# Message passing with a residual layer norm: a two-bank prologue, ranges of 56 rows to a side, and a lag of six slots

## The chip, the cores and the metric

One core of one Trainium2 chip. The metric is the device time of one execution in microseconds (us), the median of several.

## The reference

50,000 edges join 100,000 nodes of 128 features; `dst` is sorted. Each edge takes its source row, multiplies it with 9 edge attributes in a tensor product of five terms, and adds the message to its destination node. The sum is added to `x` and each row is normalised.

```python
def layer(x, src, dst, edge_attr, w):
    msg = tensor_product(x[src], edge_attr, w)        # (50000, 128), five terms
    agg = segment_sum(msg, dst, num_segments=100000)  # dst is sorted
    return layernorm(x + agg / sqrt(10))              # over the 128 features
```

## The kernel before

The edges go in 98 slots of 512. GpSimd gathers the source rows (`xg`), TensorE transposes them and builds the coefficients (`c_ps`), VectorE forms the products (`prod`), TensorE applies the weights, and ScalarE copies the messages and stores them in order to `msg_scratch`. The nodes go in 98 blocks of 1024, in the same slots, `LAG` slots behind: SyncE loads for each of 8 groups of 128 nodes the message rows around its middle node (`win`; `WE` rows to a side), GpSimd turns their destinations into offsets (`dloc`), VectorE compares them into a 0/1 `mask`, TensorE sums by a matmul with it, and VectorE and ScalarE normalise and store. The prologue finds where each group's rows lie by a search over `dst`: TensorE picks rows into PSUM, VectorE and ScalarE count in them, and SyncE reads the counts as addresses. Every engine runs its slots in program order.

Of the kernel before, what the change touches and what calls it, by code (L numbers as in the profile page):

```python
# [24 lines left out]
CT = P // CN  # L25
WE = 64
NR = P if RT > 1 else WE
NP = OT * P // WN // 2
NO = 98
LAG = 7  # L30
WINS = 4
XB = 8
PE_TILES = 4
STORED = 1
ROW = P + 1
TERMS = 5
# [36 lines left out]
def build(nc, x, nodes_in, srcT, src_tail, dst, dstT, dst_tail, attrT, wall, cst, gsel, out, FORCE=0):  # L73

    ctx = ExitStack()
    with ctx:
# [44 lines left out]
        cut = sb("cut", [P, NB])  # L121
        less = sb("less", [P, DC])
        sign = sb("sign", [P, DC])
        inrow = sb("inrow", [P, NB])
# [41 lines left out]

        s_dz = sem("s_dz")
        s_tz = sem("s_tz")
        s_hz = sem("s_hz")
# [195 lines left out]

        def row_ps(odd):

            return agg_ps[0:NO, 0:OT // 2, :] if odd else agg_ps[0:NO, OT // 2:OT, :]

        def rows_pe(pe, pairs):  # L370


            for i in pairs:
                for odd in (True, False):
                    if odd and i == NP:
                        continue
                    if odd:
                        need(pe, s_cv, i)
                    else:
                        need(pe, s_ca, i)  # L380
                    pe.wait_ge(s_sel, 1)
                    pe.wait_ge(s_iota, 1)
                    nc.tensor.matmul(row_ps(odd).rearrange("p j f -> p (j f)")[:, 0:DC + 1],
                                     sel[0:DK, i if odd else NP + i, :], dhf[0:DK, :], start=True,
                                     stop=True).then_inc(s_gr, 1)

        def count_dve(dve, pairs):
            v = nc.vector
            dve.wait_ge(s_iota, 2)
            for i in pairs:  # L390
                dve.wait_ge(s_gr, 2 * i + 1)
                rows = row_ps(True).rearrange("p j f -> p (j f)")
                v.tensor_scalar(less[0:NO, :], rows[:, 0:DC], cut[0:NO, i:i + 1], 0.0, ALU.is_lt, ALU.add,
                                accum_out=inrow[0:NO, i:i + 1])
                v.tensor_copy(full[0:NO, i:i + 1], rows[:, DC:DC + 1]).then_inc(s_cv, 1)

        def count_act(act, pairs):

            act.wait_ge(s_iota, 2)
            for i in pairs:  # L400
                act.wait_ge(s_gr, 2 * i + 2 if i < NP else 2 * NP + 1)
                rows, c = row_ps(False).rearrange("p j f -> p (j f)"), NP + i
                nc.scalar.activation(sign[0:NO, :], rows[:, 0:DC], ACT.Sign, bias=cut[0:NO, c:c + 1], scale=-1.0,
                                     accum_out=inrow[0:NO, c:c + 1])
                nc.scalar.copy(full[0:NO, c:c + 1], rows[:, DC:DC + 1]).then_inc(s_ca, 1)

        def prologue_dve(dve):
# [3 lines left out]
            v.memset(src_tab[:, E_FULL * QT:NQ * QT], 0)  # L411
            v.memset(dst_tab[:, E_FULL * QT:NQ * QT], NO_NODE).then_inc(s_tz, 1)
            v.memset(gsel_sb[:, :], 0.0)
            v.memset(ht[:, :], 0.0).then_inc(s_hz, 1)
            v.memset(win[:, 0, 0, :], -1.0).then_inc(s_pad, 1)
            v.memset(eps_sb[:, :], EPS)
# [88 lines left out]
        def pool_slot(pool, q0, s, at, nodes):  # L505
            q = q0 + s
            o = q - LAG
            if nodes and 0 <= o + 1 < NO:

                hn, w, first = (o + 1) % 2, (o + 1) % WINS, (o + 1) * OT  # L510
                need(pool, s_mask, o)
                pool.wait_ge(s_iota, 4)
                pool.wait_ge(s_win[w], 16 * NP * ((o + 1) // WINS + 1))
                nc.gpsimd.tensor_tensor(dloc[0:NR, hn, :], win[0:NR, w, :, P], node_base[0:NR, first:first + OT],  # L514
                                        ALU.subtract).then_inc(s_dl, 1)
            if q + XB - 1 < NQ:
                pool_gather(pool, q + XB - 1)

# [56 lines left out]
        def pe_slot(pe, q0, s, at, nodes):  # L575
# [3 lines left out]
            if at + s == 0:  # L579
                pe_coef(pe, 0, 0, (2,))  # L580
                pe_coef(pe, 0, 0, (0, 1))
            if exists(at, s - 1, NQ):
# [85 lines left out]
        def dve_slot(dve, q0, s, at, nodes):  # L668
# [34 lines left out]
            if norm:  # L703
                ln_shift(dve, o % 2, o - 2)
            if edge:
                product(0, 2)
            if stats:

                if PE_TILES < OT:
                    dve.wait_ge(s_yv, o)  # L710
                if PE_TILES:
                    dve.wait_ge(s_y, o)
                ln_stats(y[:, y1, :, :], p % 2, range(OT)).then_inc(s_st, 1)
            if stats:
                ln_parts(dve, p % 2, p)
# [19 lines left out]
        def act_transposed(act, q0, s):  # L735
# [3 lines left out]
            nc.scalar.copy(xts[:, side(s), :], xt_ps[:, :]).then_inc(s_xtc, 1)  # L739

        def act_slot(act, q0, s, at, nodes):
            q = q0 + s
# [9 lines left out]
            if nodes and exists(at, s - LAG - 1, NO) and PE_TILES:  # L752
# [7 lines left out]
                last.then_inc(s_y, 1)  # L760
            if nodes and exists(at, s - LAG + 2, NO):

                xo = (o + 2) % WINS
                if PE_TILES:
                    need(act, s_agg, 2 * o - 2)
                if PE_TILES < OT:
                    need(act, s_yv, o - 1)
                act.dma_start(xn[:, xo * OT:(xo + 1) * OT, :].rearrange("p j d -> p (j d)"),
                              nodes_in[(o + 2) * P:(o + 3) * P, :]).then_inc(s_xn[xo], 16)
            if norm:  # L770
# [12 lines left out]
            if exists(at, s - 1, NQ):  # L783

                need(act, s_m, q - 1)
                act.wait_ge(s_mt, q)
                nc.scalar.copy(mts[:, :], mt_ps[:, :]).then_inc(s_mtc, 1)  # L787
            if nodes and exists(at, s - LAG - 3, NO):

# [4 lines left out]
            if exists(at, s - 2, NQ):  # L794
# [3 lines left out]
                act.dma_start(msg_d[bass.ds(rows, QE), :].rearrange("(p t) d -> p (t d)", t=QT),  # L798
                              mrow[:, h, :, :].rearrange("p t d -> p (t d)")).then_inc(s_ms[h], 16)
            if norm:  # L800
                ln_apply(on[:, y2, :, :], y[:, y2, :, :], o % 2, range(3, OT)).then_inc(s_norm, 1)
# [5 lines left out]
        def sp_slot(sp, q0, s, at, nodes):  # L807

            q = q0 + s
            o = q - LAG  # L810
            if nodes and exists(at, s - LAG + 3, NO):
                w = (o + 3) % WINS
                if (o + 3) % 2 == 0:
                    _, los[:] = nc.values_load_multi_w_load_instructions(  # L814
                        lo_row[0:1, (o + 3) * NP:(o + 5) * NP], engines=[mybir.EngineType.SP], min_val=0,
                        max_val=N_EDGES, skip_runtime_bounds_check_because="a sum of a histogram of N_EDGES edges")
                first = (o + 3) % 2 * NP

                for t in (q - 3, q - 4):
                    sp.wait_ge(s_ms[t % 2], 16 * (min(t, NQ - 2 + t % 2) // 2 + 1))  # L820
                need(sp, s_agg, 2 * o)
                for i in range(NP):
                    rows = msg_d[bass.ds(los[first + i] + (P - WE), 2 * WE), :]
                    if RT > 1:
                        sp.dma_start(win[:, w, i, :], rows).then_inc(s_win[w], 16)  # L825
                    else:
                        sp.dma_start(win[0:WE, w, 2 * i:2 * i + 2, :],
                                     rows.rearrange("(t p) d -> p t d", p=WE)).then_inc(s_win[w], 16)
            if exists(at, s + 3, NQ) and s % 2:
                harmonics_in(sp, q + 3)  # L830
            if q in (2, 3, 5, 6):
                harmonics_sp(sp, (2, 3, 5, 6).index(q) + 1)

        SHARED = LAG - 3

# [87 lines left out]
        def general_dve(dve):  # L923
            v = nc.vector
            v.memset(rows_y, 0.0).then_inc(s_gy, 1)
            dve.wait_ge(s_gtri, 2)
# [21 lines left out]
            def normalise(o):  # L948
# [5 lines left out]
                ln_shift(dve, 0, o)  # L954
            dve.wait_ge(s_xn[0], 32 * RT)
            normalise(0)
            with dve.Fori(1, NO) as o:
                dve.wait_ge(s_xn[0], o * (32 * RT) + 32 * RT)
                normalise(o)
# [36 lines left out]
        def _(pool):  # L996
            prologue_pool(pool)
            pool_gather(pool, 0)
            tables_pool(pool)
            for q in range(1, XB - 1):  # L1000
                pool_gather(pool, q)
# [8 lines left out]
        def _(act):  # L1010
            prologue_dma_act(act)
            high_act(act, 0)
            middle_act(act, 0)
            count_act(act, range(0, NP - 1))
            act_transposed(act, 0, 0)
            count_act(act, range(NP - 1, NP + 1))
            straight(act, act_slot, False, 0, SHARED)

# [6 lines left out]
        def _(dve):  # L1025
            prologue_dve(dve)
            count_dve(dve, range(0, NP))
            sorted_dve(dve)
            windows_dve(dve)
# [10 lines left out]
        def _(pe):  # L1040
            rows_pe(pe, range(0, NP - 1))
            pe.wait_ge(s_cst, 16)
            pe_transpose(pe, 0, 0)
            rows_pe(pe, range(NP - 1, NP + 1))
            pe.wait_ge(s_wsc, 1)
# [155 lines left out]
```

## Time and profile before

| quantity | before |
|---|---|
| time, median of 3 (lowest, highest) | 732.7 us (728.82, 733.45) |
| the profiled execution: its time, its span | 730.76 us, 729.0 us |
| busy share: PE, DVE, ACT, POOL | 84%, 88%, 78%, 59% |
| DMA: moved, mean rate over the span | 216.81 MB, 297 GB/s |
| chain that ended last, by engine | DVE 26%, SyncE's queue 23%, issue 19%, DMA 15%, POOL 7%, PE 6% |
| window loads (SyncE) | 784 of 64.5 KB |
| gathers (GpSimd) | 392 |

The busy shares are over the whole span. The chain is followed back from the last instruction, at each step to what released it; its shares say where the time of that one chain lay. PE is TensorE, DVE VectorE, ACT ScalarE, POOL GpSimd.

### The profile page before, as it was taken

To read this page: it belongs to the slowest core of one execution; us is meant where nothing else is said; L and a number is where in the kernel's file an instruction comes from. 1 tells how busy PE (TensorE), PEld (TensorE's weight loads), DVE (VectorE), ACT (ScalarE), POOL (GpSimd) and SP (SyncE) were. 2 spreads that over 40 slices of the span, in tenths; PEclk is the share of its full clock that TensorE was granted. 3 is DMA by queue.
4 is the path that set the end of the run, shared out by engine and by line. 5 is a ranking of instruction groups with operands and counts; after the bars stand their busy time and mean duration, and the time that the engine had idled before them with its cause. 6 is when DMAs were issued, how large, how long until landed. Compare 5 with 4: busy or idle time off the path is not lost.

```text
span 729.0 us, 20787 instructions
## 1 busy us (share of the span) xinstructions
PE 614.8 (84%) x5922; PEld 283.3 (39%) x6016; DVE 638.5 (88%) x1925; ACT 568.3 (78%) x1411; POOL 429.5 (59%) x502
## 2 busy tenths in 40 slices
PE   2877699999998898899889898889889998899662
PEld 0223344444444443344344444444334443444331
DVE  4586599999999999899999999899989998999663
ACT  1444188888888888788888888888888887888766
POOL 7777876565676666666666666576656765500000
PEclk9999799999999999999999999999999999999855
DMA  6248899999999999999999999999999999999983
GB/s 197 74 118 250 271 260 327 327 336 327 324 329 330 317 322 322 310 332 330 313 337 341 321 337 321 340 309 333 328 315 329 347 318 318 327 312 288 290 251 119
DMA packets 175153, 216.81 MB, mean 297 GB/s; under 512 B 25039, under 2 KB 129396, under 8 KB 175031
## 3 DMA queue, kind: packets, MB, share of 16 engines
q10 hardware_dynamic: 42785, 129.03, 49.1%
q1 hardware_dynamic: 119702, 60.65, 31.6%
q0 software_dynamic: 12544, 25.72, 12.5%
q8 instruction: 50, 0.82, 0.5%
q14 instruction: 72, 0.59, 0.2%
HBM read 134.82 MB, written 80.41 MB: 295 GB/s over the span
## 4 chain that ended last, share of the span: by engine, by line
DVE 26%; SPq 23%; issue 19%; DMA 15%; POOL 7%; PE 6%; ACT 2%; ACTq 0%; POOLq 0%; another core or an unknown queue 0%; DVEq 0%
SPq L825 20%; DVE prod L687 10%; DMA win<-msg_scratch 8%; DVE st L615 8%; POOL xg L500 7%; DMA msg_scratch<-mrow 5%; SPq L814 3%; DVE ha_y L697 2%; PE c_ps L541 2%; ACT search_on L655 1%; PE mt_ps L588 1%; DVE rstd L640 1%; PE mt_ps L591 1%; DVE nmr L645 1%; DVE both L623 1%
## 5 line engine op out<-in xcount | busy, mean ns | idle before, releaser
L500 POOL DMA_INDIRECT xg<-x,src_tab x392 | 405.5, 1034 | 130.8 <-issue 127.3
L655 ACT ACTIVATE search_on<-ha_y,nmr,rstd 128x128 f32<-128x128 f32 x784 | 322.2, 482 | 59.8 <-DVE nmr L645 58.5
L687 DVE TENSOR_TENSOR prod<-xts,c_ps 128x1024 f32<-128x1024 f32 (+1 forms) x294 | 299.4, 1024 | 3.5 <-PE c_ps L541 3.0
L541 PE MATMUL c_ps<-ht,gsel_sb 128*128 128x512 bf16 x396 | 120.2, 385 | 66.9 <-DVE prod L687 63.6
L615 DVE BATCH_NORM_STATS2 st<-ha_y 128x6 f32<-128x128 f32 x784 | 160.7, 279 | 0.0
L557 PEld LDWEIGHTS agg_ps<-win,mask 64*64 64x64 f32 x3136 | 89.5, 138 | 79.5 <-issue 79.5
L572 PE MATMUL agg_ps<-xn,cst_sb 128*128 128x512 f32 x196 | 107.2, 630 | 12.8 <-ACT ha_y L759 12.8
L557 PE MATMUL agg_ps<-win,mask 64*64 64x128 f32 x3136 | 114.2, 285 | 0.0
L514 POOL TENSOR_TENSOR dloc<-win,node_base 128x8 f32<-128x8 f32 x98 | 20.6, 210 | 148.6 <-DMA win<-msg_scratch 146.1
L588 PE MATMUL mt_ps<-prod,w_sb 128*32 128x512 f32 x784 | 105.3, 609 | 2.4 <-DVE prod L687 2.4
L729 DVE TENSOR_TENSOR mask<-iota_f,dloc 128x512 f32<-128x512 f32 x98 | 67.4, 688 | 42.6 <-POOL dloc L514 22.1
L591 PE MATMUL mt_ps<-prod,w_sb 128*32 128x512 f32 x588 | 101.9, 595 | 0.0
L541 PEld LDWEIGHTS c_ps<-ht,gsel_sb 128*128 128x128 bf16 x490 | 32.6, 97 | 167.2 <-DVE prod L687 158.7
L697 DVE TENSOR_TENSOR ha_y<-xn,agg_ps 128x512 f32<-128x512 f32 x98 | 66.8, 681 | 4.0 <-PE agg_ps L557 4.0
L526 PE MATMUL xt_ps<-cst_sb,xg 128*128 128x128 f32 x392 | 64.0, 286 | 4.3 <-ACT mrow L782 4.3
L739 ACT COPY xts<-xt_ps 128x512 f32<-128x512 f32 x98 | 55.4, 565 | 8.5 <-PE xt_ps L526 8.5
L602 PE MATMUL xt_ps<-cst_sb,mts 128*128 128x128 f32 x392 | 59.4, 274 | 0.0
L787 ACT COPY mts<-mt_ps 128x512 f32<-128x512 f32 x98 | 57.4, 586 | 0.7 <-PE mt_ps L591 0.7
L602 PEld LDWEIGHTS xt_ps<-cst_sb,mts 128*128 128x128 f32 x392 | 49.2, 142 | 19.9 <-issue 1.5
L759 ACT COPY ha_y<-agg_ps 128x512 f32<-128x512 f32 x98 | 55.6, 567 | 1.5 <-PE agg_ps L557 1.5
L782 ACT COPY mrow<-xt_ps 128x512 f32<-128x512 f32 x98 | 56.7, 578 | 0.0
L651 ACT ACTIVATE std<-tot,eps_sb 128x8 f32<-128x8 f32 x98 | 29.4, 301 | 31.1 <-DVE tot L635 28.5
(70 smaller groups left out, 310.0 us busy)
## 6 DMA issues: line engine op xcount, KB each, us to landing
win<-msg_scratch SPq DMA_DIRECT2D x784, 64.5 KB
xn<-nodes_in ACTq DMA_DIRECT2D x98, 512.0 KB
out<-search_on ACTq DMA_DIRECT2D x98, 512.0 KB
msg_scratch<-mrow ACTq DMA_DIRECT2D x98, 258.0 KB
xg<-x,src_tab POOLq DMA_INDIRECT x392
ht<-harm_scratch SPq DMA_DIRECT2D x48, 60.0 KB
harm_scratch<-hp SPq DMA_DIRECT2D x6, 250.0 KB
harm_scratch<-hp SPq DMA_DIRECT2D x6, 200.0 KB
```

Of the source, the lines that this page charges most:

```text
L500: pool.indirect_dma_start(out=xg[:, b, t, :], out_offset=None, in_=x[:, :], in_offset=bass.IndirectOffsetOnAxis(ap=src_tab[:, c:c + 1], ax ...
L541: last = nc.tensor.matmul(pair[:, i, :], gsel_sb[:, c * P:(c + 1) * P], ht[:, s % WINS * QE:(s % WINS + 1) * QE], start=True, stop=True)
L557: last = nc.tensor.matmul(agg_ps[c * CN:(c + 1) * CN, j, :], mask[b * WN:b * WN + NR // RT, ho, i, :], win[b * WN:b * WN + NR // RT, w, i, ...
L572: nc.tensor.matmul(agg_ps[:, j:end, :], ident, xn[:, xo + j:xo + end, :], start=True, stop=True, skip_group_check=True)
L588: nc.tensor.matmul(mt_ps[c * MUL:(c + 1) * MUL, :], wc, prod[:, 1 - h, c, :], start=True, stop=(c == 0), tile_position=(0, c * MUL))
L591: last = nc.tensor.matmul(mt_ps[c * MUL:(c + 1) * MUL, :], w_sb[:, (1 + c) * MUL:(2 + c) * MUL], prod[:, 1 - h, 4, :], start=False, stop=T ...
L602: last = nc.tensor.transpose(m_ps[:, t * P:(t + 1) * P], mts[:, t * P:(t + 1) * P], perm)
L615: last = nc.vector.bn_stats(st[:, sl, j, :], yt[:, j, :])
L655: last = nc.scalar.activation(ot[:, j, :], yt[:, j, :], ACT.Identity, bias=nmr[:, sl, j:j + 1], scale=rstd[:, sl, j:j + 1])
L687: v.tensor_tensor(prod[:, h, c:c + n, :], xts[:, h, :].unsqueeze(1).to_broadcast([P, n, QE]), pair[:, 0:n, :], ALU.mult).then_inc(s_prod, 1)
L697: v.tensor_tensor(y[:, y1, PE_TILES:OT, :], xn[:, y1 * OT + PE_TILES:(y1 + 1) * OT, :], agg_ps[:, PE_TILES:OT, :], ALU.add).then_inc(s_yv, 1)
L825: sp.dma_start(win[:, w, i, :], rows).then_inc(s_win[w], 16)
```

## The change

- Ranges: `WE` goes from 64 to 56, so a window load takes the middle 112 rows of 128 into partitions 8 to 119. All of `win` is set to -1 in the prologue, not the first tile's first slice alone.
- Lag: `LAG` goes from 7 to 6. Window loads are issued `WAHEAD` = 2 slots before the node block's slot (3 before); in slot numbers of the edges that is the same slot as before. Addresses are read into registers for 4 blocks at a time, not 2.
- Gathers: they are issued `AHEAD` = 3 slots ahead, not 7 (`XB` - 1).
- Prologue: each counting engine gets two banks (`row_ps`), and `less` and `sign` two buffers; TensorE runs 10 matmuls on zeros first (`warm_pe`); the sortedness test goes before the counting.
- In a slot: the node block's statistics go before the product of terms 0 and 1; the residual's loads are issued later in ScalarE's slot, but one block further ahead, and the first four in the prologue; from slot 10 on ScalarE, not SyncE, issues the loads of `ht`.

```diff
-WE = 64
+WE = 56
+EDGE = (P - 2 * WE) // 2
-LAG = 7
+LAG = 6
+AHEAD = 3
+WAHEAD = 2
+OFFS = 4
+HT_ACT = 10
+WARM = 10
...
-        def row_ps(odd):
-            return agg_ps[0:NO, 0:OT // 2, :] if odd else agg_ps[0:NO, OT // 2:OT, :]
+        def row_ps(odd, i):
+            if odd:
+                bank = agg_ps[0:NO, (i % 2) * (OT // 2):(i % 2 + 1) * (OT // 2), :]
+                return bank.rearrange("p j f -> p (j f)")
+            return c_ps[1][0:NO, i % 2, :]
+        def warm_pe(pe):
+            pe.wait_ge(s_warm, 1)
+            zeros = mask[:, 0, :, :].rearrange("p j f -> p (j f)")
+            for _ in range(WARM):
+                nc.tensor.matmul(mt_ps[:, :], zeros[:, 0:P], zeros, start=True, stop=True)
...
-                        need(pe, s_cv, i)
+                        need(pe, s_cv, i - 1)
...
-                        need(pe, s_ca, i)
+                        need(pe, s_ca, i - 1)
...
+            v.memset(mask[:, 0, :, :], 0.0).then_inc(s_warm, 1)
...
-            v.memset(win[:, 0, 0, :], -1.0).then_inc(s_pad, 1)
+            v.memset(win[:, :, :, :], -1.0).then_inc(s_pad, 1)
...
-            if q + XB - 1 < NQ:
-                pool_gather(pool, q + XB - 1)
+            if q + AHEAD < NQ:
+                pool_gather(pool, q + AHEAD)
...
-            if edge:
-                product(0, 2)
             if stats:
...
                 ln_stats(y[:, y1, :, :], p % 2, range(OT)).then_inc(s_st, 1)
+            if edge:
+                product(0, 2)
...
-            if nodes and exists(at, s - LAG + 2, NO):
-                xo = (o + 2) % WINS
-                if PE_TILES:
-                    need(act, s_agg, 2 * o - 2)
...
+            if nodes and exists(at, s - LAG + 3, NO) and o >= 1:
+                if PE_TILES:
+                    act.wait_ge(s_agg, 2 * o)
...
+                nodes_act(act, o + 3)
...
+            if exists(at, s + 3, NQ) and s % 2 and q >= HT_ACT:
+                harmonics_in(act, q + 3)
...
-            if nodes and exists(at, s - LAG + 3, NO):
-                w = (o + 3) % WINS
-                if (o + 3) % 2 == 0:
+            if nodes and exists(at, s - LAG + WAHEAD, NO):
+                w = (o + WAHEAD) % WINS
+                if (o + WAHEAD) % OFFS == 0:
...
-                need(sp, s_agg, 2 * o)
+                need(sp, s_agg, 2 * (o + WAHEAD - 3))
...
-                        sp.dma_start(win[:, w, i, :], rows).then_inc(s_win[w], 16)
+                        sp.dma_start(win[EDGE:P - EDGE, w, i, :], rows).then_inc(s_win[w], 16)
...
-            if exists(at, s + 3, NQ) and s % 2:
+            if exists(at, s + 3, NQ) and s % 2 and q < HT_ACT:
                 harmonics_in(sp, q + 3)
...
-        SHARED = LAG - 3
+        SHARED = LAG - WAHEAD
...
-            count_act(act, range(0, NP - 1))
+            for n in range(WINS):
+                nodes_act(act, n)
+            count_act(act, range(0, NP))
...
+            sorted_dve(dve)
             count_dve(dve, range(0, NP))
-            sorted_dve(dve)
...
-            rows_pe(pe, range(0, NP - 1))
+            warm_pe(pe)
+            rows_pe(pe, range(0, NP))
```

## Rows read from the trace of the kernel before

**Rows 1.** Timeline of VectorE, 29 to 100 us: start, duration, instruction, idle before and releaser

```profile
61.55 2.94 DVE L687 TENSOR_TENSOR prod<-xts,c_ps 128x512 f32<-128x512 f32 x3
...
78.75 0.69 DVE L729 TENSOR_TENSOR mask<-iota_f,dloc 128x512 f32<-128x512 f32 x1 [9.63 <-POOL dloc L514]
```

**Rows 2.** The chain that ended last, whole span: start, duration, what

```profile
77.48 1.00 POOL xg L500
...
107.64 1.13 DVE prod L687
...
113.92 1.13 DVE prod L687
...
700.49 5.07 DMA win<-msg_scratch
```

**Rows 3.** The page: DMA share in 40 slices, and SyncE's hardware queue

```profile
DMA  6248899999999999999999999999999999999983
...
q1 hardware_dynamic: 119702, 60.65, 31.6%
```

More of the change, by code:

```diff
@@ L121, in build @@
         cut = sb("cut", [P, NB])
-        less = sb("less", [P, DC])
-        sign = sb("sign", [P, DC])
+        less = sb("less", [P, 2, DC])
+        sign = sb("sign", [P, 2, DC])
         inrow = sb("inrow", [P, NB])
@@ L167, in build @@
         s_dz = sem("s_dz")
+        s_warm = sem("s_warm")
         s_tz = sem("s_tz")
@@ L377, in rows_pe @@
                     if odd:
-                        need(pe, s_cv, i)
+                        need(pe, s_cv, i - 1)
                     else:
-                        need(pe, s_ca, i)
+                        need(pe, s_ca, i - 1)
                     pe.wait_ge(s_sel, 1)
                     pe.wait_ge(s_iota, 1)
-                    nc.tensor.matmul(row_ps(odd).rearrange("p j f -> p (j f)")[:, 0:DC + 1],
+                    nc.tensor.matmul(row_ps(odd, i)[:, 0:DC + 1],
                                      sel[0:DK, i if odd else NP + i, :], dhf[0:DK, :], start=True,
@@ L391, in count_dve @@
                 dve.wait_ge(s_gr, 2 * i + 1)
-                rows = row_ps(True).rearrange("p j f -> p (j f)")
-                v.tensor_scalar(less[0:NO, :], rows[:, 0:DC], cut[0:NO, i:i + 1], 0.0, ALU.is_lt, ALU.add,
+                rows = row_ps(True, i)
+                v.tensor_scalar(less[0:NO, i % 2, :], rows[:, 0:DC], cut[0:NO, i:i + 1], 0.0, ALU.is_lt, ALU.add,
                                 accum_out=inrow[0:NO, i:i + 1])
@@ L401, in count_act @@
                 act.wait_ge(s_gr, 2 * i + 2 if i < NP else 2 * NP + 1)
-                rows, c = row_ps(False).rearrange("p j f -> p (j f)"), NP + i
-                nc.scalar.activation(sign[0:NO, :], rows[:, 0:DC], ACT.Sign, bias=cut[0:NO, c:c + 1], scale=-1.0,
+                rows, c = row_ps(False, i), NP + i
+                nc.scalar.activation(sign[0:NO, i % 2, :], rows[:, 0:DC], ACT.Sign, bias=cut[0:NO, c:c + 1], scale=-1.0,
                                      accum_out=inrow[0:NO, c:c + 1])
@@ L580, in pe_slot @@
                 pe_coef(pe, 0, 0, (2,))
+                pe.wait_ge(s_ca, NP + 1)
                 pe_coef(pe, 0, 0, (0, 1))
@@ L739, in act_transposed, with nodes_act @@
             nc.scalar.copy(xts[:, side(s), :], xt_ps[:, :]).then_inc(s_xtc, 1)
+        def nodes_act(act, n):
+            xo = n % WINS
+            act.dma_start(xn[:, xo * OT:(xo + 1) * OT, :].rearrange("p j d -> p (j d)"),
+                          nodes_in[n * P:(n + 1) * P, :]).then_inc(s_xn[xo], 16)
         def act_slot(act, q0, s, at, nodes):
@@ L760, in act_slot @@
                 last.then_inc(s_y, 1)
-            if nodes and exists(at, s - LAG + 2, NO):
-                xo = (o + 2) % WINS
-                if PE_TILES:
-                    need(act, s_agg, 2 * o - 2)
[L766 to L769, printed above, removed]
             if norm:
@@ L787, in act_slot @@
                 nc.scalar.copy(mts[:, :], mt_ps[:, :]).then_inc(s_mtc, 1)
+            if nodes and exists(at, s - LAG + 3, NO) and o >= 1:
+                if PE_TILES:
+                    act.wait_ge(s_agg, 2 * o)
+                if PE_TILES < OT:
+                    act.wait_ge(s_yv, o)
+                nodes_act(act, o + 3)
             if nodes and exists(at, s - LAG - 3, NO):
@@ L810, in sp_slot @@
             o = q - LAG
-            if nodes and exists(at, s - LAG + 3, NO):
-                w = (o + 3) % WINS
-                if (o + 3) % 2 == 0:
+            if nodes and exists(at, s - LAG + WAHEAD, NO):
+                w = (o + WAHEAD) % WINS
+                if (o + WAHEAD) % OFFS == 0:
                     _, los[:] = nc.values_load_multi_w_load_instructions(
-                        lo_row[0:1, (o + 3) * NP:(o + 5) * NP], engines=[mybir.EngineType.SP], min_val=0,
+                        lo_row[0:1, (o + WAHEAD) * NP:min(o + WAHEAD + OFFS, NO) * NP], engines=[mybir.EngineType.SP], min_val=0,
                         max_val=N_EDGES, skip_runtime_bounds_check_because="a sum of a histogram of N_EDGES edges")
-                first = (o + 3) % 2 * NP
+                first = (o + WAHEAD) % OFFS * NP
                 for t in (q - 3, q - 4):
                     sp.wait_ge(s_ms[t % 2], 16 * (min(t, NQ - 2 + t % 2) // 2 + 1))
-                need(sp, s_agg, 2 * o)
+                need(sp, s_agg, 2 * (o + WAHEAD - 3))
                 for i in range(NP):
@@ L924, in general_dve @@
             v = nc.vector
+            dve.wait_ge(s_xn[0], 16)
             v.memset(rows_y, 0.0).then_inc(s_gy, 1)
@@ L954, in normalise @@
                 ln_shift(dve, 0, o)
-            dve.wait_ge(s_xn[0], 32 * RT)
+            dve.wait_ge(s_xn[0], 16 + 32 * RT)
             normalise(0)
             with dve.Fori(1, NO) as o:
-                dve.wait_ge(s_xn[0], o * (32 * RT) + 32 * RT)
+                dve.wait_ge(s_xn[0], o * (32 * RT) + 32 * RT + 16)
                 normalise(o)
@@ L999, in _ @@
             tables_pool(pool)
-            for q in range(1, XB - 1):
+            for q in range(1, AHEAD):
                 pool_gather(pool, q)
@@ L1013, in _ @@
             middle_act(act, 0)
-            count_act(act, range(0, NP - 1))
+            for n in range(WINS):
+                nodes_act(act, n)
+            count_act(act, range(0, NP))
             act_transposed(act, 0, 0)
-            count_act(act, range(NP - 1, NP + 1))
+            count_act(act, (NP,))
             straight(act, act_slot, False, 0, SHARED)
@@ L1040, in _ @@
         def _(pe):
-            rows_pe(pe, range(0, NP - 1))
+            warm_pe(pe)
+            rows_pe(pe, range(0, NP))
             pe.wait_ge(s_cst, 16)
             pe_transpose(pe, 0, 0)
-            rows_pe(pe, range(NP - 1, NP + 1))
+            rows_pe(pe, (NP,))
             pe.wait_ge(s_wsc, 1)
```

## The prediction

> Between the first node mask and the last window load the kernel is paced by two things. VectorE repeats a slot every 6.28 us where nothing holds it up (107.64 to 113.92), but the first mask starts at 78.75 and the last window lands at 705.56, so 97 steps took 6.46 us each [rows 1, 2]. The difference is DMA: the engines are busy over nine tenths in nearly every slice [rows 3].
>
> Start. VectorE idles 9.63 us before the first mask, because GpSimd's subtraction for it is queued behind the gathers [rows 1]. Before, 56 gathers stand ahead of it, afterwards 32; 24 gathers of at least 1.00 us bring GpSimd forward by over 24 us, so it stops being the limit [rows 2]. The first mask then follows slot 5's products, which end at 64.5 [rows 1]; two banks for each counting engine and a warm TensorE take perhaps 4 us out of the search, and the first window may be 2 us late. I put the first mask at 62, about 17 us earlier.
>
> Steady part. Queue q1 holds 31.6% of the span, 230 us; its window loads are 100,352 of 119,702 packets, 193 us by packets, and an eighth of that, 24 us, goes [rows 3]. That is 0.25 us a step: 6.46 falls below VectorE's 6.28, which then paces. With some waits left I take 6.37, so 97 steps are 618 us.
>
> End. From the last window's landing to the end stay 23 us [rows 2]. Sum: 62 + 618 + 23 = 703 us, and 2 us more for the median against the span: 705 us.
>
> The strongest way to be slower is that the slot taken from the lag makes every mask wait for its window (a window load takes 5.07 us [rows 2]); a step of 6.75 us would give 62 + 655 + 23 + 2 = 742 us.
>
> I predict 705 us, range 691 to 723, with chances of 0.86 for faster by over 1%, 0.07 for within 1%, and 0.07 for slower by over 1%.

## The result, and the profile after

The changed kernel takes 799.78 us (median of 4, 792.83 to 801.61) against 730.76 us before (median of 4): the ratio is 1.092, with a 95% interval of 1.084 to 1.101. It is slower by 9%, where 705 us was forecast. Of the runs told below, the profiled execution of the kernel with 64 rows put back was a slow one (814.39 us at a granted clock of 0.952), so that kernel's time is the median of its other three and its profile is not read.

The page of the changed kernel: its DMA share in 40 slices, and SyncE's hardware queue (packets, MB, share of 16 engines' span).

```profile
span 797.0 us, 20803 instructions
...
DMA  8558899999989999999998999999899899999983
...
q1 hardware_dynamic: 104008, 51.60, 25.3%
```

Against [rows 3]: SyncE's queue q1 moves 9 MB less (an eighth of the windows, and the loads of `ht` that went to ScalarE's q10), and the DMA engines have gaps that they did not have before: over the span they moved 264 GB/s in place of 297. So the amount that the DMA engines move is not what stretched the time.

The timeline of VectorE in the changed kernel: start, duration, instruction.

```profile
56.19 2.95 DVE L707 TENSOR_TENSOR prod<-xts,c_ps 128x512 f32<-128x512 f32 x3
59.05 0.69 DVE L749 TENSOR_TENSOR mask<-iota_f,dloc 128x512 f32<-128x512 f32 x1
```

Against [rows 1]: the first mask starts at 59.05 instead of 78.75, right behind the products and without a wait. The start gained 19.7 us.

The last mask by the timelines, before and after, in the same columns:

```profile
709.85 0.69 DVE L729 TENSOR_TENSOR mask<-iota_f,dloc 128x512 f32<-128x512 f32 x1
779.79 0.69 DVE L749 TENSOR_TENSOR mask<-iota_f,dloc 128x512 f32<-128x512 f32 x1
```

From the first mask to the last, 97 steps went from 631.1 us (78.75 to 709.85, 6.51 each) to 720.7 us (59.05 to 779.79, 7.43 each). The three parts add up: 19.7 us gained ahead of the first mask, 89.6 us lost in the steps, 1.9 us gained behind the last mask (19.2 to 17.2), together the 68.0 us between the spans.

What VectorE waited for, first in the kernel before, then in the changed one: instruction, releaser, total us, times, longest us. "Issue" means that no releaser is seen just ahead; for the mask it is the offsets on GpSimd (`dloc`) that came late: every mask that waited in the changed kernel started at most 0.09 us after them.

```profile
DVE mask L729 <- POOL dloc L514: 22.1, 6, 9.6
DVE mask L729 <- issue: 20.6, 22, 2.1
...
DVE rstd L640 <- ACT std L651: 2.6, 2, 1.4
```

```profile
DVE rstd L660 <- ACT std L671: 70.6, 65, 2.4
DVE mask L749 <- issue: 47.5, 39, 6.2
DVE mask L749 <- POOL dloc L533: 8.5, 3, 5.3
```

Two waits grew. The reciprocal (`rstd`) waits 70.6 us for ScalarE's square root (`std`), which stands first in ScalarE's slot: ScalarE is still at the slot before. And the mask waits 56.0 us for its offsets, which wait for the window: in 54.0 of the 56.0 us GpSimd had itself been waiting for the window's landing. Before, 9.6 of the mask's 42.7 us were the one wait at the start.

ScalarE's slot shows why it is late. First the kernel before, then the changed one (start, duration, instruction, idle before it and releaser; ACTq is ScalarE's queue issuing a DMA):

```profile
251.78 0.34 ACTq L792 DMA_DIRECT2D out<-search_on  x1
...
251.98 0.57 ACT L782 COPY mrow<-xt_ps 128x512 f32<-128x512 f32 x1
252.46 0.58 ACT L787 COPY mts<-mt_ps 128x512 f32<-128x512 f32 x1
252.58 0.34 ACTq L798 DMA_DIRECT2D msg_scratch<-mrow  x1
252.97 2.03 ACT L655 ACTIVATE search_on<-ha_y,nmr,rstd 128x128 f32<-128x128 f32 x5
```

```profile
350.00 0.35 ACTq L764 DMA_DIRECT2D xn<-nodes_in  x1
...
350.14 0.57 ACT L799 COPY mrow<-xt_ps 128x512 f32<-128x512 f32 x1
350.39 1.16 ACTq L816 DMA_DIRECT2D out<-search_on  x1
350.62 0.58 ACT L804 COPY mts<-mt_ps 128x512 f32<-128x512 f32 x1
351.59 0.45 ACTq L822 DMA_DIRECT2D msg_scratch<-mrow  x1
352.09 2.03 ACT L675 ACTIVATE search_on<-ha_y,nmr,rstd 128x128 f32<-128x128 f32 x5 [0.89 <-issue]
```

Before, the two issues hide behind the copies and the normalising (`search_on`, written from `nmr` and `rstd`) follows the copy of `mts` at once. After, the residual's load (`xn`) is issued right ahead of the output's: the output's issue takes 1.16 us in place of 0.34, the message store's 0.45, and the normalising stands idle for 0.89 us. In every second slot the issue of `ht` comes on top.

What SyncE waited for, before and after, in the same columns:

```profile
SPq L825 <- DMA msg_scratch<-mrow: 7.6, 7, 3.3
```

```profile
SPq L851 <- DMA msg_scratch<-mrow: 110.1, 60, 6.9
```

The columns are total us, times, longest us. The window loads, which seldom waited for a message store, now wait for it in 60 places.

### The profile page after: what moved, and what is told of

Its sections match the earlier page's. It is cut to its first block, busy times and chain, and to the rows that moved or that the text cites. A ratio compares the mean times of both kernels' runs of the same rounds, so it can differ in the third digit from the quotient of the medians.

```text
span 797.0 us, 20803 instructions
## 1 busy us (share of the span) xinstructions
PE 619.8 (78%) x5941; PEld 286.7 (36%) x6036; DVE 643.6 (81%) x1926; ACT 561.0 (70%) x1411; POOL 433.0 (54%) x502
## 4 chain that ended last, share of the span: by engine, by line
ACT 21%; PE 19%; issue 18%; DVE 14%; DMA 11%; SPq 11%; ACTq 5%; POOL 0%; DVEq 0%; POOLq 0%
ACT search_on L675 14%; SPq L851 9%; DMA msg_scratch<-mrow 7%; DVE prod L707 6%; PE agg_ps L576 4%; PE c_ps L560 4%; DMA win<-msg_scratch 4%; PE agg_ps L591 3%; DVE st L635 3%; ACT xts L759 3%; PE xt_ps L545 2%; ACTq L822 2%; ACT mrow L799 2%; PE xt_ps L622 2%; ACT std L671 1%
## 5 line engine op out<-in xcount | busy, mean ns | idle before, releaser
L519 POOL DMA_INDIRECT xg<-x,src_tab x392 | 409.8, 1045 | 143.3 <-issue 140.9
L560 PE MATMUL c_ps<-ht,gsel_sb 128*128 128x512 bf16 x395 | 133.5, 386 | 138.6 <-DVE prod L707 133.9
L591 PE MATMUL agg_ps<-xn,cst_sb 128*128 128x512 f32 x196 | 105.3, 620 | 16.2 <-ACT ha_y L785 16.2
L576 PEld LDWEIGHTS agg_ps<-win,mask 64*64 64x64 f32 x3136 | 87.9, 136 | 78.0 <-issue 78.0
L576 PE MATMUL agg_ps<-win,mask 64*64 64x128 f32 x3136 | 112.1, 281 | 0.0
L660 DVE RECIPROCAL rstd<-std 128x8 f32<-128x8 f32 x98 | 19.8, 202 | 72.8 <-ACT std L671 70.6
```

The lines of the kernel that those rows point to most:

```text
L519: pool.indirect_dma_start(out=xg[:, b, t, :], out_offset=None, in_=x[:, :], in_offset=bass.IndirectOffsetOnAxis(ap=src_tab[:, c:c + 1], ax ...
L560: last = nc.tensor.matmul(pair[:, i, :], gsel_sb[:, c * P:(c + 1) * P], ht[:, s % WINS * QE:(s % WINS + 1) * QE], start=True, stop=True)
L576: last = nc.tensor.matmul(agg_ps[c * CN:(c + 1) * CN, j, :], mask[b * WN:b * WN + NR // RT, ho, i, :], win[b * WN:b * WN + NR // RT, w, i, ...
L591: nc.tensor.matmul(agg_ps[:, j:end, :], ident, xn[:, xo + j:xo + end, :], start=True, stop=True, skip_group_check=True)
```

## The experiments

Each was timed beside the kernel before (731.1 us median in the first four, 730.91 us in the last two). Ratios are to it. "Step" is the time from the first mask's start to the last's by the timeline, divided by 97. The two waits are VectorE's, from the list of waits (for the mask, both lines added). "Lands" is the median time from the start of a message store's issue to its last landing update between 100 and 690 us; "issues" is the sum of the 98 output issues and of the 98 message stores' issues.

| kernel | time, us | ratio (95%) | step | wait before rstd | before mask | message lands | issues, out and message |
|---|---|---|---|---|---|---|---|
| before | 730.76 | 1 | 6.51 | 2.6 | 42.7 | 6.14 | 34.0, 34.8 |
| changed | 799.78 | 1.092 (1.084 to 1.101) | 7.43 | 70.6 | 56.0 | 6.90 | 57.3, 62.9 |
| 1: `xn` and `ht` back | 752.62 | 1.030 (1.023 to 1.037) | 6.96 | 6.2 | 83.7 | 5.28 | 34.0, 37.2 |
| 2: `ht` back | 822.67 | 1.123 (1.113 to 1.133) | 7.71 | 28.1 | 125.3 | 6.84 | 47.1, 58.2 |
| 3: lag 7 back | 781.14 | 1.069 (1.061 to 1.078) | 7.21 | 104.7 | 4.9 | 6.63 | 58.2, 58.8 |
| 4: 64 rows back | 803.91 | 1.100 (1.091 to 1.109) | | | | | |
| 5: 1 and 3 together | 698.42 | 0.957 (0.947 to 0.967) | 6.31 | 6.0 | 25.5 | 6.56 | 34.3, 35.7 |
| 6: `xn` back | 752.25 | 1.027 (1.017 to 1.036) | 6.92 | 13.1 | 71.8 | 5.54 | 34.6, 35.2 |

### 1. ScalarE's issues as before

```diff
-HT_ACT = 10
+HT_ACT = NQ
...
                 last.then_inc(s_y, 1)
+            if nodes and exists(at, s - LAG + 2, NO) and o >= 2:
...
+                if PE_TILES:
+                    act.wait_ge(s_agg, 2 * o - 2)
+                if PE_TILES < OT:
+                    act.wait_ge(s_yv, o - 1)
+                nodes_act(act, o + 2)
...
-            if nodes and exists(at, s - LAG + 3, NO) and o >= 1:
...
-                nodes_act(act, o + 3)
```

> The changed kernel with ScalarE's queue relieved: the loads of ht go back to SyncE in every slot, and the residual's load goes back to its old place in ScalarE's slot (behind the copy of y, two blocks ahead). All else stays changed: lag 6, 112 rows, early statistics. Theory A (ScalarE paces the changed kernel, since four issues in a row stand between its copies and its normalising: out 57 us, message stores 63 us, ht 53 us, xn 36 us of issuing against 34, 35, 0 and 36 before): ScalarE's idle time before the normalising falls from 145 us between 100 and 690 us to under 80, the step from 7.4 to about 6.4 us, and the time to 700 to 725 us. Theory B (the lag of 6 makes masks wait for windows): the step stays above 7 us, the time above 770 us, and VectorE's waits before the mask grow. Theory C (windows of 112 rows at partition 8 move worse): no change, about 795 us.

It took 752.62 us, 47 us less than the changed kernel. None of the theories holds as it stands: A had forecast a step of 6.4 us and at most 725 us, B over 770 us, C no change; the step is 6.96 us. VectorE's waits in this kernel:

```profile
DVE mask L749 <- issue: 77.1, 56, 4.9
DVE mask L749 <- POOL dloc L533: 6.6, 3, 3.4
DVE rstd L660 <- ACT std L671: 6.2, 7, 1.2
```

The wait for ScalarE is nearly gone (6.2 us), and the wait for the window has grown to 83.7 us: a second limit stood right under the first. The chain that ended last, between 312 and 335 us, shows it as a loop (start, duration, what):

```profile
313.07 0.12 DVE mask L749
...
317.13 5.94 DMA msg_scratch<-mrow
...
327.91 3.71 DMA win<-msg_scratch
...
333.39 0.12 DVE mask L749
```

The mask at 333.39 waited for its window, the window loads for a message store to land, and that store stood in a slot of ScalarE whose first instruction, the square root, needs the sums that VectorE makes right behind the mask at 313.07. The two masks are three slots apart, so this round of 20.32 us makes 6.77 us a slot. ScalarE's slot in this kernel looks as before the change:

```profile
350.47 0.34 ACTq L816 DMA_DIRECT2D out<-search_on  x1
...
351.09 0.34 ACTq L822 DMA_DIRECT2D msg_scratch<-mrow  x1
351.48 2.03 ACT L675 ACTIVATE search_on<-ha_y,nmr,rstd 128x128 f32<-128x128 f32 x5
```

### 2. Only ht back on SyncE

```diff
-HT_ACT = 10
+HT_ACT = NQ
```

> The changed kernel with the loads of ht alone back on SyncE; the residual's load stays late in ScalarE's slot. Theory A: ScalarE loses 53 us of issuing and part of what the two stores behind it gained, so the time falls by 40 to 70 us, to 730 to 760 us, and the alternation of long and short steps goes. Theories B and C: within 10 us of 800 us.

It took 822.67 us, 23 us more than the changed kernel, where all theories had it the same or faster. So the number of issues on ScalarE alone is not the point: with `ht` gone from ScalarE but `xn` still ahead of the stores, their issues stay long (47.1 and 58.2 us) and the message lands as late as in the changed kernel (6.84 us). SyncE has more to issue, and the windows come later still: the mask waits 125.3 us. TensorE's granted clock averaged 0.932 in this run, against 0.975 in the changed kernel; whether that added to the 23 us or came of the longer waits, no run tells. VectorE's waits:

```profile
DVE mask L749 <- issue: 114.2, 46, 6.6
DVE rstd L660 <- ACT std L671: 28.1, 37, 2.0
DVE mask L749 <- POOL dloc L533: 11.1, 4, 5.7
```

### 3. Only the lag of 7 back

```diff
-LAG = 6
+LAG = 7
...
-WAHEAD = 2
+WAHEAD = 3
```

> The changed kernel with the lag of 7 slots back (window loads issued three slots ahead of their block, as before, so at the same edge slot). Theory A: ScalarE's issues stay, so the step stays at 7.2 to 7.5 us, and the time is 780 to 805 us. Theory B: every mask has a slot more for its window, the step falls to about 6.4 us, and the time to 705 to 730 us. Theory C: about 800 us.

It took 781.14 us, 19 us less than the changed kernel, with a step of 7.21 us: theory A's forecast. The waits trade places:

```profile
DVE rstd L660 <- ACT std L671: 104.7, 64, 3.3
DVE mask L749 <- POOL dloc L533: 4.9, 1, 4.9
```

With a slot more the mask waits only once, and VectorE waits for ScalarE instead.

### 4. Only the 64 rows back

```diff
-WE = 56
+WE = 64
```

> The changed kernel with 64 rows to a side back, so windows of 128 rows into all partitions. Theory C (112 rows at partition 8 move worse): the step falls by over 0.5 us and the time under 750 us. Theories A and B: the windows' DMA time of about 20 us comes back but is not what paces, so the time is 795 to 815 us.

It took 803.91 us, as theories A and B had it; its interval (1.091 to 1.109) overlaps that of the changed kernel (1.084 to 1.101). The windows of 112 rows are not the cause, and while other things pace they bring nothing that can be told apart.

### 5. ScalarE's issues and the lag of 7 back together

The edits of the first and the third.

> The changed kernel with both of these put back: ScalarE's issues (ht on SyncE, the residual's load in its old place, two blocks ahead) and the lag of 7. The 56 rows, the prologue, the gathers three ahead and the early statistics stay. Theory D (two limits of nearly the same height, the order of ScalarE's issues at about 7.4 us a step and the lag of 6 at about 7.0 us; putting one back uncovers the other): VectorE's waits before the reciprocal and before the mask, 66 and 34 us in the changed kernel between 100 and 690 us, both fall below 20 us, the step goes to 6.3 to 6.45 us and the time to 695 to 715 us. Theory E (what is left of the change, the gathers three ahead or the early statistics, costs as well): the step stays at 6.6 us or more and the time above 720 us.

It took 698.42 us, 4.3% less than the kernel before. The step is 6.31 us, and both waits are small:

```profile
DVE mask L749 <- issue: 17.5, 14, 2.6
DVE mask L749 <- POOL dloc L533: 8.0, 5, 2.8
DVE rstd L660 <- ACT std L671: 6.0, 9, 1.6
```

The mask's 25.5 us lie a little over the 20 us that theory D gave; its step and its time hold. Putting back one part gave 47 us, the other 19 us, both together 101 us: two limits of similar height, of which each hides the other. The rest of the change, gathers three ahead and early statistics among it, costs nothing that shows here.

The early statistics even seem to help. Where nothing holds VectorE up, a slot now takes 6.07 us from mask to mask, in place of the 6.28 us of the kernel before:

```profile
159.15 0.68 DVE L749 TENSOR_TENSOR mask<-iota_f,dloc 128x512 f32<-128x512 f32 x1
...
165.23 0.68 DVE L749 TENSOR_TENSOR mask<-iota_f,dloc 128x512 f32<-128x512 f32 x1
```

Before, VectorE's sums of the statistics stood right behind the statistics themselves; now a product lies between. No run puts the statistics back alone, so this is read from the timelines and not shown. The DMA engines are as full as in the kernel before, with 303 GB/s over the span:

```profile
DMA  8657899999999999999999999999999999999983
...
q1 hardware_dynamic: 107158, 54.18, 32.0%
```

### 6. Only xn back

The second and third hunks of the first experiment, with `HT_ACT` left at 10.

> The changed kernel with the residual's load alone back in its old place; ht stays on ScalarE from slot 10, the lag stays 6. Theory F (the place of the residual's load is ScalarE's part: behind the copies it stands ahead of the output and message stores on the same queue, so both issue longer and the message lands late): the output's and the messages' issues fall from 57 and 63 us to under 45 us each, the message lands in 4.5 us or less in the median, and the time is 735 to 760 us. Theory G (it is the number of issues on ScalarE, ht's 53 us among them): the time stays at 770 to 795 us, with VectorE waiting over 35 us before the reciprocal.

It took 752.25 us, the same as with `ht` put back as well. The issues fall to 34.6 and 35.2 us, and they and the time are what theory F forecast. The message lands in 5.54 us, above the 4.5 us that theory F named. The landing does not order the kernels either: it is 6.56 us in the fastest one. VectorE's waits:

```profile
DVE mask L749 <- issue: 63.4, 59, 3.4
DVE rstd L660 <- ACT std L671: 13.1, 22, 1.0
```

So ScalarE's part is the `xn` load alone. The edit moves it forward in the slot and also from three blocks ahead to two, and no run parts the two; that in the changed kernel the long issues come directly behind `xn` speaks for the place. Whether `ht` on ScalarE would cost anything with the lag of 7 was not tried.

## Why the prediction was wrong

**The main cause.** A step is the time from the 0/1 mask that VectorE builds for one block of nodes to the mask for the next. Two parts of the change made it longer, from 6.51 to 7.43 us.

The first is an order within ScalarE's program. The residual's load `xn` was moved to right ahead of the output store and the message store (and to one block further ahead; no run parts the two). There it delays both: in sum, the issues of 98 output stores went from 34.0 to 57.3 us and those of 98 message stores from 34.8 to 62.9 us. ScalarE's normalising waits behind them, and VectorE waits 70.6 us for ScalarE's square root (2.6 us before).

The second is the lag: the node blocks run 6 slots behind the edges in place of 7. A mask needs its window of message rows, the window load needs a message store to have landed, and ScalarE stores a message only after the square root at the head of its slot, which needs sums that VectorE makes behind an earlier mask. By the program this way comes back to a mask after three slots with the lag of 6 and after four with the lag of 7. With ScalarE's loads put back and the lag still 6, one round took 20.32 us: 4.06 from the mask to the message store, 5.94 until it landed, 4.84 for the eight window issues, 3.71 until the last of them landed, and 1.77 to the mask. By three that is 6.77 us a slot, more than the 6.28 that VectorE took; by four it would be 5.08, an estimate from this one round.

With `xn` alone put back the kernel took 752.25 us, with the lag of 7 alone 781.14 us, with both put back (and the loads of `ht` on SyncE, which by itself does not help) 698.42 us, against 799.78 us. The last is 4.3% faster than the kernel before, and of the changed kernels whose waits stand here it alone has both waits small (6.0 us for ScalarE, 25.5 us before the mask).

Point by point:

- **Start: right, with sizes that were off.** The first mask was forecast at 62 us and came at 59.05 us (78.75 before). GpSimd's first subtraction did cease to be the limit; 52 gathers stood ahead of it before, and not the 56 that were counted, and 32 after, and it came 19.9 us earlier. The products ahead of the mask ended 5.4 us earlier where the search was to give "perhaps 4 us", a figure that no run shows by itself, and the 2 us for a late first window were not needed.
- **Step: this is what failed.** The prediction let VectorE pace at 6.28 us, since DMA would fall out of the way, and took 6.37 with some waits left. It priced DMA and VectorE, and put ScalarE at nothing without a reason, though the diff moves two loads within ScalarE's queue or onto it; for the slot that the lag gave up it had only the 0.09 us a step of some waits left. From the first mask to the last window's landing 618 us were forecast and 718.7 measured (59.05 to 777.77), 7.41 us a step: 101 us too many, of which the start gave back 3 and the end 4; the whole miss is 95 us.
- **The step came out near 6.37 where the two parts were undone, but in part by luck.** With ScalarE's loads and the lag of 7 put back it was 6.31 us and the time 698.42 us. But VectorE's own slot had become shorter there, 6.07 us in place of 6.28, which the prediction put at nothing and which fits the earlier place of the statistics. What waits add to that slot was 0.23 us a step before and is 0.24 us there; the prediction had it fall to 0.09.
- **The rival was half of it.** The prediction named masks that wait for their windows, at 6.75 us a step and 742 us. With only `xn` put back that is most of what is left: waits of 71.8 us before the mask, a step of 6.92 us, 752.25 us. Slower by over 1% had a chance of 0.07, and the other half, ScalarE, was not among the rivals.
- **DMA: over-sized, and not shown to be the limit.** 24 us of packets were to go from SyncE's queue. With `xn`, `ht` and the lag put back, so that the queue carries the same loads as before but for the rows, it held 32.0% of 693.1 us, 222 us against 230: 8 to 9 us less, for 6.5 MB less. The DMA engines were over nine tenths busy in nearly every slice of that kernel too, at 303 GB/s against 297, and its steps were shorter all the same, so the busy share that the prediction went by does not tell what paced the kernel before. With 64 rows put back alone the changed kernel took 803.91 us, no measurable difference; what the rows are worth with the two parts undone was not tried.
- **End: near, from a misread row.** The landing at 705.56 us that was taken for the last window's is that of the last block but one; the last window landed at 709.27 us, right ahead of GpSimd's last subtraction (709.4). So 23 us were forecast behind the last window where 19.7 stood before, and 19.2 were measured (777.77 to 797.0). By the same slip the step before was put at 6.46 us and not at 6.50.

The Trainium skill says in "DMA: Bandwidth & Descriptors", section "Issuing engines are not separate DMA queues", that the sequencer's time to initiate a DMA is "usually small relative to the DMA itself". The trace agrees with the sentence and shows its limit: a message store's issue averages 0.64 us (62.9 us by 98) against the 6.90 us in which it lands, but ScalarE computes nothing in the part that its copies don't cover, 0.89 us in one slot of the changed kernel, and VectorE waited 70.6 us in all for what ScalarE computes next.

"Perfetto Trace Analysis" of the Trainium skill, section "DMA Instruction — HWDGE (DVE, Sync)", says that the span recorded for an issue holds the wait for the shared descriptor generator as well as its work. That fits an output issue of 1.16 us behind `xn` in that slot and of 0.34 us in a slot of the kernel before; no run here parts the wait from the work.

## What to carry to other kernels

When a diff moves DMA issues onto or within a computing engine's program, cost that engine's slot as if each issue were work: look at what hides it, and at which store that others wait for now stands behind it. When a slot of slack is taken out of a pipeline, follow the way from the producer's store to the consumer and on until it comes back to where it began, and divide its time by the slots that it spans: here 20.32 us by three is over VectorE's slot, and by four it is not. Take the slack out only after what lengthens that way is gone. And when one repair gives less than the loss, look which wait has grown: here putting back ScalarE's loads gave 47 us, the lag of 7 gave 19 us, and both together 101 us.

## What the runs showed of the hardware that was not expected

- What stands ahead of a DMA issue can matter more than how many there are. With `xn` issued early in ScalarE's slot, the 98 issues each of `xn`, output and message took 35.8, 34.6 and 35.2 us in sum. With `xn` late and right ahead of the stores, and one block further ahead, theirs took 57.3 and 62.9 us, and `xn` itself stayed at 35.5 us. Taking the loads of `ht` away then brought the two stores' issues only to 47.1 and 58.2 us.
- Taking `ht`'s 42 issues off ScalarE, which held it for 52.7 us in the changed kernel, and giving them to SyncE made that kernel slower by 23 us (822.67 us), as long as `xn` stood late; with `xn` early the two placements came out alike (752.62 and 752.25 us).
